# A copy moved from VectorE to ScalarE, and new orders at three places of an attention and expert-FFN kernel

## The chip, the cores and the metric

The kernel runs on one core of one Trainium2 chip. The metric is the device time of one execution in microseconds (us); three runs of the kernel before gave 432.37, 432.66 and 435.8 us. TensorE (PE in the profile) multiplies matrices, VectorE (DVE) and ScalarE (ACT) do element-wise work, GpSimd (POOL) does some of it and issues DMAs, and SyncE (SP) only issues DMAs.

## The reference, cut to what matters

One layer: 16-head cross-attention of 256 queries on 1601 keys, for 4 batches, then a mixture of 8 experts of which each token uses two. All arithmetic is float32.

```python
xn = layernorm(x)                                  # 4 x 256 x 128
q, k, v = xn @ Wq + bq, ctx @ Wk + bk, ctx @ Wv + bv   # 16 heads of 8
scores = einsum('bhqd,bhkd->bhqk', q, k) / sqrt(128) + mask * -1e9
x = x + (softmax(scores) @ v) @ Wo + bo
xn = layernorm(x)
gate = top2(softmax-weights of l2norm(xn @ Wp.T) @ l2norm(sim).T)
x = x + sum over e of gate[e] * (gelu(xn @ W1[e] + b1[e]) @ W2[e] + b2[e])
```

## The kernel before, in words

Scores are computed transposed: 128 keys on the partitions, 4 heads x 256 queries along the free axis. A batch has 4 head groups of 13 key tiles (the last with 65 keys), so 52 **slots**; the 4 batches have 208 slots, numbered g. In each slot TensorE computes one tile of scores into one of two PSUM tensors (`scores`, L793), VectorE adds the mask and writes the tile to one of 9 buffers (`add_mask`, L1320), and ScalarE takes the exponential in place, two slots later in its own order (`exps`, L1010, EXP_LAG). In even slots TensorE multiplies finished tiles with the values (`values`, L844), which sums over a head group's 13 tiles in the single PSUM tensor `pv`, with a column of ones for the softmax sums.

When a head group is complete, **take_values** copies `pv` (128 x 256) to the SBUF tile `osum`. It stands in slots 7, 19, 33 and 45 of a batch (slot 7 belongs to the group of the batch before), 15 times in the slots and once behind them. TensorE's next `values` start a new sum in the same `pv`, and so wait for the copy; the step `oT` transposes `osum`, and VectorE divides by the sums.

All other small work is a list of **steps** (kind, batch, part) written by hand with the slot at which each stands: `ctxT`, `kT` and `v` make the next batch's keys and values, `maskT` transposes the masks, `shift` a bound on the scores, `onT`, `wo`, `xnT`, `gate`, `combT` and `b2` lead from the attention to the experts. Each step is a matmul or transpose on TensorE into one of three PSUM tensors (`misc` and two `ffn`, later `misc` alone) and a reader on ScalarE or VectorE. Up and down projections of the experts of the batch before, **units**, stand in slots too. Unit n waits until unit n-2 has been read. ScalarE runs four gelus in slots 26 and 2 (`GELU_SLOTS`): there its order is one exponential, a table load, four gelus, a table load, and the exponentials of the slots that follow. Behind slot 207 the last steps (`after`) and units run with nothing else: this is the last stretch, where `normalise` scales the second layer norm and `judge` (L1326 to L1329) tests the softmax sums.

Every engine runs its instructions strictly in the written order. SyncE's queue, from the end of batch b's slots to batch b+1: `stack_keys(b+1, 0)` (12 DMAs, after GpSimd has split the keys), `load_ctx(b+2)` (4 DMAs), `place_shift(b+1)` (3 DMAs), `load_mask(b+1, ...)` (2 DMAs, the masks of slots 10 to 12), and 36 DMAs for the other head groups. Slot 0 of batch b+1 holds the step `maskT` part 5 and then the batch's first scores, which wait for the keys and the shift.

Of the kernel before, what the change touches and what calls it, by code (L numbers as in the profile page):

```python
# [45 lines left out]
COMBINE_SLOT = 25  # L46
MIXED_SLOTS = [29, 29, 31, 31, 33, 33, 35, 35, 37, 37, 39, 39, 41, 43, 45, 47]
DOWN_SLOTS = [57, 57, 59, 59, 61, 61, 63, 63]
SOON_SLOTS = [23, 26, 28, 30, 36]
BUFFERS = 9  # L50
WARM = 8
FILL = {("kT", 3): 4, ("maskT", 0): 8, ("shift", 0): 2, ("v", 0): 2, ("maskT", 1): 2, ("maskT", 2): 6}
# [4 lines left out]
def layer(nc, x, ctx_kv, mask, Wq, bq, Wk, bk, Wv, bv, Wo, bo, Wp, sim, temp, W1, b1, W2, b2, out):  # L57
# [34 lines left out]

    first_batch = [(2, "maskT", 0, 3), (3, "maskT", 0, 4), (4, "maskT", 0, 5), (6, "maskT", 0, 6),
                   (5, "xnT0", 0, 1), (9, "xnT0", 0, 2), (11, "q", 0, 1), (13, "q", 0, 2),
                   (29, "simT", 0, 0), (31, "WpT", 0, 0), (33, "WpSim", 0, 0)]
    during = [(0, "maskT", 0, 5), (2, "maskT", 0, 6), (3, "v", 0, 1), (6, "v", 0, 2), (8, "v", 0, 3), (9, "oT", -1, 3),
              (10, "ctxT", 1, 0), (11, "onT", -1, 0), (12, "ctxT", 1, 1), (13, "wo", -1, 0), (14, "ctxT", 1, 2),
              (15, "ctxT", 1, 3), (16, "kT", 1, 0), (17, "kT", 1, 1), (18, "xnT", -1, 0), (19, "gate", -1, 0),
# [68 lines left out]
    with ExitStack() as ctx:  # L167
# [97 lines left out]
        def attempt(ctx, exact):  # L265
# [155 lines left out]
            def _(sp):  # L421
# [25 lines left out]
                def stack_keys(b, hg):  # L447
                    if b > 0 or hg > 0:

                        sp.wait_ge(ksplit_done, b + 1)  # L450
                    if b > 0:

                        sp.wait_ge(scored, (b - 1) * SLOTS + (hg + 1) * NCH)
                    for kp in range(PARTS):
                        if b == 0 and hg == 0:

                            sp.wait_ge(*((k0_done, NK4), (k1_done, NK4), (ksplit_done, 1))[kp])
                        if b == 0 and hg == 0 and kp == PARTS - 1:
                            continue
                        times = PARTS - kp  # L460
                        for head in range(HG * hg, HG * hg + HG):
                            pair, a = head // 2, head % 2
                            row = RT * a + ROW0[kp]
                            sp.dma_start(kstack[row:row + times * HD, pair, :],
                                         each_row(kpart[kp][head * HD:(head + 1) * HD, :], times)
                                         ).then_inc(ks_in[hg], 16)
# [30 lines left out]
                for b in range(B):  # L497
                    if b == 0:
                        load_mask(2, 0, SOON)
                        sp.dma_start(w1[:, :, :], W1.rearrange("e d f -> d e f")).then_inc(w1_in, 16)  # L500

                        sp.wait_ge(qabs_done, 2)
                        sp.dma_start(w2[:, :, :], W2.rearrange("e (c p) d -> p (e c) d", p=P)).then_inc(w2_in, 16)
                    if b + 1 < B:
                        if b < 2:
                            load_mask((1, 3)[b], 0, MB)
                        stack_keys(b + 1, 0)
                        if b + 2 < B:
                            load_ctx(b + 2)
                        place_shift(b + 1)  # L510
                        load_mask(b + 1, MB, NM2)
                        stack_keys(b + 1, 1)
                        stack_keys(b + 1, 2)
                        stack_keys(b + 1, 3)
                    if b > 0:
                        sp.wait_ge(result_ready, b)
                        sp.dma_start(out[b - 1].rearrange("(t p) d -> p t d", p=P),
                                     xs[:, (b - 1) * TT:b * TT, :]).then_inc(out_done, 16)
# [146 lines left out]
            def _(pe):  # L665
# [250 lines left out]
                for g in values_left:  # L916
                    values(g)
                for n in range(first_after, len(steps) - 1):
                    if steps[n][0] == "combT":

                        for unit in mixed[:2]:
                            ffn_unit(B - 1, unit)
                    misc_step(n, *steps[n])
                    for unit in late_at.get(steps[n][0], []):
                        ffn_unit(B - 2, unit)
                    if steps[n][0] == "gate":
                        for unit in first_half:
                            ffn_unit(B - 1, unit)
                for unit in mixed[2:] + last_half:
                    if unit == last_half[0]:  # L930
                        misc_step(len(steps) - 1, *steps[-1])
                    ffn_unit(B - 1, unit)
# [3 lines left out]
            def _(act):  # L936
# [61 lines left out]
                def stack_last_parts():  # L998

                    act.wait_ge(ksplit_done, 1)  # L1000
                    for head in range(HG):
# [2 lines left out]
                        act.dma_start(kstack[row:row + HD, pair, :],  # L1004
                                       kpart[PARTS - 1][head * HD:(head + 1) * HD, :]).then_inc(ks_in[0], 16)

                def exps(g):
                    k = KEYS[g % NCH]
                    act.wait_ge(masked_done, g + 1)
                    nc.scalar.activation(tiles[0:k, g % NB, :], tiles[0:k, g % NB, :], ACT.Exp).then_inc(exp_done, 1)  # L1010
# [36 lines left out]
                for b in range(B):  # L1047
                    for slot in range(SLOTS):

                        for step in at_slot[b, slot]:  # L1050
                            misc_step(*step)
                        if b * SLOTS + slot >= EXP_LAG:
                            exps(b * SLOTS + slot - EXP_LAG)
                        for fb, unit in units_in(b, slot):
                            if reader[place[unit]] == "pre_act":
                                hidden(fb, unit)
                        for h, gelu_slot in enumerate(GELU_SLOTS):
                            fb = b - 1 - gelu_slot // SLOTS
                            if slot == gelu_slot % SLOTS and fb >= 0:
                                for e in range(HALF):  # L1060
                                    gelu(fb, h, e)
# [17 lines left out]
            def _(dve):  # L1079
# [376 lines left out]
                for b in range(B):  # L1456
                    for slot in range(SLOTS):
                        g = b * SLOTS + slot
                        if g in taken_at:
                            take_values(taken_at[g])  # L1460
                        if b == 0 or slot % 2 == 0:
                            for step in at_slot[b, slot]:
                                misc_step(*step)
# [28 lines left out]
                            take_unit(fb, unit)  # L1492
                take_values(B * HG - 1)
                for n in range(first_after, len(steps) - 1):
                    if steps[n][0] == "xnT":
                        normalise(B - 1)
                    if steps[n][0] == "b2":
                        judge()
                    if steps[n][0] == "combT":

                        between = [lambda: choose(B - 1, 0), lambda: choose(B - 1, 1), lambda: combine(B - 1)]
                        for unit in first_half:
                            take_unit(B - 1, unit)
                            if unit[3] == 0 and unit[2] < len(between):
                                between[unit[2]]()
                    misc_step(n, *steps[n])
                    for unit in late_at.get(steps[n][0], []):
                        take_unit(B - 2, unit)
                for unit in mixed + last_half:
                    if unit == last_half[0]:  # L1510
                        misc_step(len(steps) - 1, *steps[-1])
                    take_unit(B - 1, unit)
# [41 lines left out]
```

## Time and profile before

| | us |
|---|---|
| median of three runs | 432.66 |
| the profiled execution | 433.99 |
| its span | 429.1 |
| busy in it: TensorE, VectorE, ScalarE | 386.4, 357.5, 313.2 |

The profiled execution took 433.99 us, of which the span of its instructions is 429.1 us and 4.9 us lie around it. Its own time is 1.33 us above the median of the runs. Times in the profile count from the start of the span. "Idle before, <- who" names the engine's idle time ahead of an instruction and what ended it.

### The profile page before, as it was taken

Reading aid. Unit: us, or ns where it says so; the run is one execution under the profiler, and the core shown is the slowest. Engines: PE = TensorE matmul, PEld = TensorE weight load, DVE = VectorE, ACT = ScalarE, POOL = GpSimd, SP = SyncE. Lnnn points to the kernel's source line nnn. Section 1 sums busy time; section 2 is a strip of 40 time slices with the busy share of each in tenths; the row PEclk is TensorE's granted clock in tenths of the full one; section 3 lists DMA queues with packets and bytes.
Section 4 is the critical chain, followed back from the end, with each engine's and each line's share of the span. In section 5 each row is a group of like instructions: output and inputs, shape, how many; then the busy total and the mean of one; then the engine's idle time right before and its main releaser. Section 6 shows DMA issues by size and latency. Waiting matters only on the chain. (4 is left out here: it accounts for less than half of the span.)

```text
span 429.1 us, 9665 instructions
## 1 busy us (share of the span) xinstructions
PE 386.4 (90%) x3758; PEld 227.7 (53%) x3758; DVE 357.5 (83%) x592; ACT 313.2 (73%) x405; POOL 85.5 (20%) x164
## 2 busy tenths in 40 slices
PE   7779978697899989999989989989979899988897
PEld 6555323233444655645744556546635565476786
DVE  4859899799899999988887999999899988935433
ACT  3428979497888797688968796779958996963342
POOL 6512052571201206503000207400001000001000
PEclk9988999699999999999999999999999999989899
DMA  6655489625435000254320000243300000000000
GB/s 151 187 143 131 78 243 308 223 52 141 102 76 158 2 2 1 42 132 109 72 41 0 2 2 3 49 85 69 64 15 2 2 2 0 5 0 14 0 0 14
DMA packets 25664, 29.16 MB, mean 68 GB/s; under 512 B 4374, under 2 KB 19724, under 8 KB 25620
## 3 DMA queue, kind: packets, MB, share of 16 engines
q1 hardware_dynamic: 23408, 24.99, 23.6%
q0 software_dynamic: 1680, 3.25, 3.0%
q8 instruction: 30, 0.49, 0.5%
q10 hardware_dynamic: 532, 0.32, 0.3%
q14 instruction: 14, 0.11, 0.1%
HBM read 16.61 MB, written 1.84 MB: 43 GB/s over the span
## 5 line engine op out<-in xcount | busy, mean ns | idle before, releaser
L1010 ACT ACTIVATE tiles<-tiles 128x1024 f32<-128x1024 f32 (+1 forms) x208 | 208.3, 1050 | 12.0 <-DVE tiles L1320 11.3
L1320 DVE TENSOR_TENSOR tiles<-score,maskT 128x1024 f32<-128x1024 f32 (+1 forms) x168 | 199.1, 1215 | 15.2 <-PE score L793 13.4
L844 PE MATMUL pv<-tiles,vals 128*9 128x256 f32 (+1 forms) x1664 | 110.4, 384 | 0.9 <-DVE osum L1380 0.8
L793 PE MATMUL score<-qstack,kstack 51*128 51x256 bf16 (+1 forms) x832 | 82.8, 279 | 16.2 <-DVE tiles L1320 16.1
L793 PEld LDWEIGHTS score<-qstack,kstack 51*128 51x128 bf16 (+1 forms) x832 | 24.8, 96 | 84.4 <-issue 40.9
L881 PE MATMUL ffn<-w,hid 128*128 128x128 f32 x512 | 67.4, 287 | 2.1 <-DVE xs L1406 1.4
L881 PEld LDWEIGHTS ffn<-w,hid 128*128 128x128 f32 x512 | 62.6, 199 | 6.8 <-issue 3.3
L871 PE MATMUL ffn<-xn2T,w 128*128 128x256 f32 x256 | 64.3, 390 | 0.5 <-DVE xs L1406 0.5
L844 PEld LDWEIGHTS pv<-tiles,vals 128*9 128x9 f32 (+1 forms) x1664 | 35.6, 90 | 45.8 <-issue 19.4
L1019 ACT ACTIVATE hid<-ffn,bias_cols 128x256 f32<-128x256 f32 x64 | 26.8, 469 | 34.3 <-PE ffn L871 33.0
L871 PEld LDWEIGHTS ffn<-xn2T,w 128*128 128x128 f32 x256 | 45.3, 190 | 11.9 <-issue 3.9
L1320 DVE TENSOR_TENSOR tiles<-score,mask_soon 128x1024 f32<-128x1024 f32 x40 | 47.9, 1216 | 2.9 <-PE score L793 2.3
L1406 DVE SCALAR_TENSOR_TENSOR xs<-ffn,comb,xs 128x128 f32<-128x128 f32 x64 | 22.3, 348 | 22.6 <-PE ffn L881 20.0
L1030 ACT ACTIVATE hid<-hid 128x1024 f32<-128x1024 f32 x32 | 31.8, 1048 | 0.8
L649 POOL TENSOR_TENSOR rstd<-var_eps,minus_half 128x2 f32<-128x2 f32 x4 | 2.8, 710 | 140.8 <-DVE var_eps L1239 140.8
L1389 DVE TENSOR_TENSOR hid<-ffn,bias_cols 128x512 f32<-128x512 f32 x32 | 21.9, 685 | 4.9 <-PE ffn L871 3.4
L603 POOL TENSOR_TENSOR kT<-kT,kpart 128x128 f32<-128x128 f32 (+1 forms) x39 | 14.9, 422 | 44.5 <-DVE ub L1142 44.5
L987 ACT ACTIVATE maskT<-misc 128x512 f32<-128x512 f32 (+1 forms) x13 | 7.3, 561 | 19.0 <-PE misc L721 18.9
L889 PE MATMUL pv<-ident 128*128 128x128 f32 x70 | 11.4, 317 | 5.2 <-DMA kstack<-kpart 3.0
L610 POOL TENSOR_TENSOR kpart<-kT,kpart 128x128 bf16<-128x128 f32 (+1 forms) x39 | 14.9, 421 | 0.2
L589 POOL DMA_DIRECT2D qstack<-q_three x12 | 7.3, 616 | 31.5 <-PE score L793 27.7
L889 PEld LDWEIGHTS pv<-ident 128*128 128x128 f32 x70 | 10.2, 225 | 5.7 <-issue 3.5
(205 smaller groups left out, 321.4 us busy)
## 6 DMA issues: line engine op xcount, KB each, us to landing
mask_nat<-in_mask_Bx1xSxS_ff_dram SPq DMA_DIRECT2D x24, 256.0 KB, 4.1
kstack<-kpart SPq DMA_DIRECT2D x64, 75.0 KB
kstack<-kpart SPq DMA_DIRECT2D x64, 50.0 KB
ctx_nat<-in_ctx_dram SPq DMA_DIRECT2D x12, 256.0 KB, 3.8
w<-in_L_ffn_W_dram SPq DMA_DIRECT2D x1, 2048.0 KB, 13.4
kstack<-kpart SPq DMA_DIRECT2D x60, 25.0 KB
q_three<-hid POOLq DMA_DIRECT2D x4, 192.0 KB, 3.9
qstack<-q_three POOLq DMA_DIRECT2D x8, 96.0 KB, 3.6
```

The lines of the kernel that those rows point to most:

```text
L603: last = nc.gpsimd.tensor_tensor(kT[:, piece], kT[:, piece], kpart[0][:, piece], ALU.subtract)
L793: last = nc.tensor.matmul(to[0:k, a * BANK + j * S:a * BANK + (j + 1) * S], kstack[rt, pair, ch * P:ch * P + k], qstack[rt, b % 2, pair], ...
L844: last = nc.tensor.matmul(pv[32 * j:32 * j + HD + 1, 0:S], vals[0:k, ch, 4 * hg + j, :], tiles[0:k, g % NB, at:at + S], start=(ch == 0), s ...
L871: last = nc.tensor.matmul(bank[:, j * S:(j + 1) * S], w1[:, h * HALF + e, c * P:(c + 1) * P], xn2T[:, :], start=True, stop=True)
L881: last = nc.tensor.matmul(bank[:, 0:D], hid[:, e * FC + c, part * P:(part + 1) * P], w2[:, (h * HALF + e) * FC + c, :], start=(c == 0), st ...
L889: nc.tensor.matmul(pv[:, S:S + P], ident[:, :], ident[:, :], start=True, stop=True)
L1010: nc.scalar.activation(tiles[0:k, g % NB, :], tiles[0:k, g % NB, :], ACT.Exp).then_inc(exp_done, 1)
L1019: last = nc.scalar.activation(hid[:, c, :], ffn[(b * UNITS + place[unit]) % 2][:, j * S:(j + 1) * S], ACT.Identity, bias=bias_cols[:, k:k ...
L1030: nc.scalar.activation(layer_e, layer_e, ACT.Gelu).then_inc(gelu_done, 1)
L1320: return nc.vector.tensor_tensor(tiles[0:k, buffer, :].rearrange("p (h s) -> p h s", h=4), scores[0:k, :].rearrange("p (h s) -> p h s", h= ...
L1389: nc.vector.tensor_tensor(hid[:, e * FC + 2 * part:e * FC + 2 * part + 2, :], ffn[(b * UNITS + place[unit]) % 2][:, :].rearrange("p (c s) ...
L1406: nc.vector.scalar_tensor_tensor(out=xs[:, n2, :], in0=ffn[n % 2][:, 0:D], scalar=comb[:, t, g_e:g_e + 1], in1=xs[:, n2, :], op0=ALU.mult, ...
```

## The change

Six edits:

1. `take_values` in the slots is done by ScalarE (`ACT.Copy`), behind the slot's exponential, and no more by VectorE. The sixteenth, behind slot 207, stays on VectorE.
2. SyncE's queue between two batches: masks and shift now stand ahead of the context of the batch after.
3. First batch: `maskT` (2, 4) goes from slot 36 to slot 34, `shift` (1) from 34 to 36, and `oT` (0, 1) from 35 to 37.
4. Last stretch, TensorE: `combT` stands ahead of the first two down units, and `b2` between these two.
5. Last stretch, VectorE: `normalise` stands behind the second of the four units of step `wo` instead of behind the fourth.
6. Last stretch, VectorE: `judge` moves from ahead of the `b2` addition to behind the first four down units, ahead of the first up unit of the second half.

```diff
-SOON_SLOTS = [23, 26, 28, 30, 36]
+SOON_SLOTS = [23, 26, 28, 30, 34]
-                   (29, "simT", 0, 0), (31, "WpT", 0, 0), (33, "WpSim", 0, 0)]
+                   (36, "shift", 1, 0), (37, "oT", 0, 1), (29, "simT", 0, 0), (31, "WpT", 0, 0), (33, "WpSim", 0, 0)]
...
                         stack_keys(b + 1, 0)
+                        load_mask(b + 1, MB, NM2)
+                        place_shift(b + 1)
                         if b + 2 < B:
                             load_ctx(b + 2)
-                        place_shift(b + 1)
-                        load_mask(b + 1, MB, NM2)
...
+                    misc_step(n, *steps[n])
                     if steps[n][0] == "combT":
-                        for unit in mixed[:2]:
-                            ffn_unit(B - 1, unit)
-                    misc_step(n, *steps[n])
+                        ffn_unit(B - 1, mixed[0])
...
-                for unit in mixed[2:] + last_half:
+                for unit in mixed[1:] + last_half:
...
+                def take_values(hgn):
+                    act.wait_ge(pv_done, (hgn + 1) * NCH)
+                    if hgn > 0:
+                        act.wait_ge(misc_full, number["oT", (hgn - 1) // HG, (hgn - 1) % HG] + 1)
+                    nc.scalar.activation(osum[:, :], pv[:, 0:S], ACT.Copy).then_inc(pv_taken, 1)
...
                         if b * SLOTS + slot >= EXP_LAG:
                             exps(b * SLOTS + slot - EXP_LAG)
+                        if b * SLOTS + slot in taken_at:
+                            take_values(taken_at[b * SLOTS + slot])
...
-                        if g in taken_at:
-                            take_values(taken_at[g])
...
-                    if steps[n][0] == "xnT":
-                        normalise(B - 1)
-                    if steps[n][0] == "b2":
-                        judge()
...
+                    for j, unit in enumerate(late_at.get(steps[n][0], [])):
+                        if steps[n][0] == "wo" and j == 2:
+                            normalise(B - 1)
                         take_unit(B - 2, unit)
                 for unit in mixed + last_half:
+                    if unit == mixed[4]:
+                        judge()
```

How it moves the instructions, at three places. First, ScalarE's order in slots 2 to 9 of batch 2, around the gelus (`hid<-hid`; `tiles<-tiles` are exponentials). Before:

```order
L1010 ACTIVATE tiles<-tiles 128x1024
L1030 ACT_TABLE_LOAD
L1030 ACTIVATE hid<-hid 128x1024 x4
L1010 ACT_TABLE_LOAD
L1010 ACTIVATE tiles<-tiles 128x1024 x7
L952 ACTIVATE ctxT<-misc 128x512
```

And now, ScalarE at the same place:

```order
L1017 ACTIVATE tiles<-tiles 128x1024
L1037 ACT_TABLE_LOAD
L1037 ACTIVATE hid<-hid 128x1024 x4
L1017 ACT_TABLE_LOAD
L1017 ACTIVATE tiles<-tiles 128x1024 x5
L1012 ACTIVATE osum<-pv 128x256
L1017 ACTIVATE tiles<-tiles 128x1024 x2
L951 ACTIVATE ctxT<-misc 128x512
```

The copy stands behind five exponentials that follow the gelus, and brings no table load of its own.

Second, TensorE in slots 34 to 38 of the first batch (`misc<-ub,negblk` is `shift`, `mask_nat` is `maskT`, `ident,osum` is `oT`):

```order
-L725 MATMUL misc<-ub,negblk 16x256
+L721 MATMUL misc<-ident,mask_nat 128x128 x4
 L793 MATMUL score<-qstack,kstack 128x256 x4
 L844 MATMUL pv<-tiles,vals 9x256 x12
+L793 MATMUL score<-qstack,kstack 128x256 x4
+L725 MATMUL ffn<-ub,negblk 16x256
+L793 MATMUL score<-qstack,kstack 128x256 x4
+L844 MATMUL pv<-tiles,vals 9x256 x8
 L738 MATMUL ffn<-ident,osum 128x128 x2
-L793 MATMUL score<-qstack,kstack 128x256 x4
-L721 MATMUL ffn<-ident,mask_nat 128x128 x4
```

The mask transposes and the shift have changed places, and `oT` stands two slots later.

Third, VectorE in the last stretch, from the combination weights' transpose on (`combT`, then L1326 to L1329 `judge`, L1257 the `b2` addition, L1406 down units). Before:

```order
L1250 COPY combT<-misc 8x256
L1326 TENSOR_SCALAR wq<-inverses 128x128
L1327 TENSOR_SCALAR inverses<-inverses 128x128
L1328 TENSOR_TENSOR inverses<-inverses,wq 128x128
L1329 TENSOR_REDUCE fine<-inverses 128x1
L1257 TENSOR_TENSOR xs<-xs,misc 128x256
L1406 SCALAR_TENSOR_TENSOR xs<-ffn,comb,xs 128x128 x4
L1389 TENSOR_TENSOR hid<-ffn,bias_cols 128x512
```

And now, VectorE at the same place:

```order
L1259 COPY combT<-misc 8x256
L1266 TENSOR_TENSOR xs<-xs,misc 128x256
L1415 SCALAR_TENSOR_TENSOR xs<-ffn,comb,xs 128x128 x4
L1335 TENSOR_SCALAR wq<-inverses 128x128
L1336 TENSOR_SCALAR inverses<-inverses 128x128
L1337 TENSOR_TENSOR inverses<-inverses,wq 128x128
L1338 TENSOR_REDUCE fine<-inverses 128x1
L1398 TENSOR_TENSOR hid<-ffn,bias_cols 128x512
```

The four instructions of `judge` have moved from ahead of the addition to ahead of the bias addition of the next up unit.

## Rows read from the trace of the kernel before

**Rows 1.** The page, part 1: busy us, share and instructions of each engine.
```profile
PE 386.4 (90%) x3758; PEld 227.7 (53%) x3758; DVE 357.5 (83%) x592; ACT 313.2 (73%) x405; POOL 85.5 (20%) x164
```

**Rows 2.** Busy time by stretch: PE, PEld, DVE, ACT, POOL, granted clock, DMA share, GB/s.
```profile
82.00:84.00 2.00, 2.00 (x24) 0.63 (x16) 0.96 (x1) 0.60 (x1) 2.00 (x7) 0.50 0.05 17
200.00:220.00 20.00, 20.00 (x218) 13.88 (x218) 17.16 (x27) 18.17 (x21) 0.00 (x0) 1.00 0.38 70
404.00:406.00 2.00, 1.97 (x9) 1.97 (x10) 0.35 (x1) 0.00 (x0) 0.00 (x0) 0.50 0.00 0
```

**Rows 3.** Timeline of SyncE's queue between batch 0 and batch 1: start, us, instruction.
```profile
91.79 9.08 SPq L464 DMA_DIRECT2D kstack<-kpart  x12
...
103.03 1.69 SPq L474 DMA_DIRECT2D qstack<-shift_part  x3
104.77 0.93 SPq L443 DMA_DIRECT2D mask_nat<-in_mask_Bx1xSxS_ff_dram  x2
```

**Rows 4.** Timeline of TensorE and VectorE at the start of batch 1.
```profile
107.82 0.63 PE L721 MATMUL ffn<-ident,mask_nat 128*128 128x128 f32 x4 [2.35 <-DMA mask_nat<-in_mask_Bx1xSxS_ff_dram]
...
108.82 4.79 DVE L1320 TENSOR_TENSOR tiles<-score,maskT 128x1024 f32<-128x1024 f32 x4 [1.83 <-PE score L793]
```

**Rows 5.** DMA issues: count, KB each, us from issue to landing.
```profile
mask_nat<-in_mask_Bx1xSxS_ff_dram SPq DMA_DIRECT2D x2, 256.0 KB, 2.8
...
out_dram<-xs SPq DMA_DIRECT2D x4, 128.0 KB, 1.8
```

**Rows 6.** Timeline of TensorE in slot 34 of batch 0.
```profile
80.12 1.01 PE L725 MATMUL misc<-ub,negblk 128*16 128x256 f32 x2 [1.43 <-DVE ub L1142]
81.60 2.75 PE L844 MATMUL pv<-tiles,vals 128*9 128x256 f32 x24
```

**Rows 7.** Instructions on the tile osum: ns min/median/max, first to last start.
```profile
L1380 DVE COPY osum<-pv x16: 410/414/425, 59.0 to 377.4; 128x256 f32<-128x256 f32 x16
...
L990 ACT ACTIVATE osum<-misc x3: 384/387/387, 215.7 to 383.0; 128x256 f32<-128x256 f32 x3
```

**Rows 8.** Timeline: exponentials behind the gelus, a copy, TensorE's next values; batches 2 and 3.
```profile
206.56 6.74 ACT L1010 ACTIVATE tiles<-tiles 128x1024 f32<-128x1024 f32 x7
...
207.30 0.41 DVE L1380 COPY osum<-pv 128x256 f32<-128x256 f32 x1
207.63 1.21 DVE L1320 TENSOR_TENSOR tiles<-score,mask_soon 128x1024 f32<-128x1024 f32 x1
...
209.17 1.48 PE L844 MATMUL pv<-tiles,vals 128*9 128x256 f32 x24
...
299.68 7.68 ACT L1010 ACTIVATE tiles<-tiles 128x1024 f32<-128x1024 f32 x8
...
302.29 1.48 PE L844 MATMUL pv<-tiles,vals 128*9 128x256 f32 x24
...
342.02 6.74 ACT L1010 ACTIVATE tiles<-tiles 65x1024 f32<-65x1024 f32 x7
...
348.01 1.48 PE L844 MATMUL pv<-tiles,vals 128*9 128x256 f32 x24
```

**Rows 9.** Timeline of VectorE and TensorE around `normalise` in the last stretch.
```profile
388.82 0.72 DVE L1265 TENSOR_SCALAR onat<-xs,moments,rstd 128x128 f32<-128x128 f32 x2
...
389.69 0.41 PE L756 MATMUL misc<-ident,onat 128*128 128x128 f32 x2 [1.17 <-DVE onat L1265]
```

**Rows 10.** Timeline of VectorE and TensorE around `judge` and `b2`.
```profile
402.09 0.20 DVE L1326 TENSOR_SCALAR wq<-inverses 128x128 f32<-128x128 f32 x1
...
402.31 0.68 PE L769 MATMUL misc<-b_rows,combT 8*128 8x128 f32 x4 [0.59 <-DVE combT L1250]
...
403.12 0.41 DVE L1257 TENSOR_TENSOR xs<-xs,misc 128x256 f32<-128x256 f32 x1
...
404.03 3.41 PE L881 MATMUL ffn<-w,hid 128*128 128x128 f32 x16 [1.04 <-DVE xs L1406]
...
408.34 0.69 DVE L1389 TENSOR_TENSOR hid<-ffn,bias_cols 128x512 f32<-128x512 f32 x1 [0.51 <-PE ffn L871]
```

More of the change, by code:

```diff
@@ L1506, in _ @@
                     misc_step(n, *steps[n])
-                    for unit in late_at.get(steps[n][0], []):
+                    for j, unit in enumerate(late_at.get(steps[n][0], [])):
+                        if steps[n][0] == "wo" and j == 2:
+                            normalise(B - 1)
                         take_unit(B - 2, unit)
                 for unit in mixed + last_half:
+                    if unit == mixed[4]:
+                        judge()
                     if unit == last_half[0]:
```

## The prediction, made before the changed kernel had run

> **What bounds the kernel now.** I read the page's busy shares first, then the busy time in stretches of 20 us, then who waited for whom, and then the timeline at each place that the diff touches. By the shares TensorE leads with 386.4 us, VectorE has 357.5 and ScalarE 313.2 [rows 1]. The stretches show that no engine is the bound throughout: from 200 to 220 us TensorE is busy for all 20.00 us and VectorE for 17.16 [rows 2], while in other stretches TensorE waits for VectorE's mask additions. ScalarE's 73% hides what matters here: its exponentials come in a steady row, and in slots 2 and 26 of a batch four gelus and two table loads put it seven us behind. TensorE feels nothing of that now, since nine buffers lie between. What the change does to this lag is the main question. Three other places where TensorE stands idle are touched: the start of batch 1, slot 34 of batch 0, and two places in the last stretch.
>
> **Start of batch 1.** Before, SyncE issues keys (91.79, 9.08 us), context, shift (103.03) and masks (104.77) [rows 3]. TensorE's `maskT` waits 2.35 us, until 107.82, for the masks, and VectorE's first mask addition of the batch starts at 108.82 after 1.83 us idle [rows 4]. In the new queue the masks are issued from 100.9 and the shift from 101.9 to 103.5. The masks land about 3 us after the start of their issue, as before (104.77 to 107.82), so at 104.0. For the landing of the 8 KB shifts no row speaks; nearest are 1.8 us (output) and 2.8 us (masks) [rows 5]. With the last shift issued at 103.0 this is 104.8 to 105.8. Now, everything up to SyncE's keys hangs on VectorE's key bound, for which TensorE waits until 80.12 [rows 6], and one removed copy ahead of it (the first, at 59.0 [rows 7]) brings it forward by 0.33. The first scores then start at 104.5 to 105.5 instead of 108.38 (0.56 behind 107.82): a gain of 2.9 to 3.9; I take **-3.4**. The rest of the machine must be there in time. It is: in slot 34 TensorE stood 1.43 us for the shift's operand, and the clock then was at half speed (0.50 for 82 to 84 us), so that 24 value matmuls took 2.75 us [rows 2, 6] where they take 1.48 [rows 8]. Edit 3 takes that wait away, worth some 2.5 us if the clock stays up, and that would be lost if SyncE's chain did not end later in any case. So edit 3 is costed at nothing by itself; it is the cover of the -3.4. The context, now issued about 2.4 us later, is needed ten slots on. The 36 key DMAs behind it start when they did. At the next two boundaries no wait for masks or shift shows; 0 there.
>
> **VectorE's copies go.** Fifteen of the sixteen copies of 414 ns leave VectorE [rows 7]; the next mask addition starts 0.33 us after such a copy does (207.30 and 207.63 [rows 8]), so 5.0 us of VectorE's time. They count only where VectorE is what TensorE waits for. I followed the fifteen: at slots 19, 33 and 45 of batch 0 the boundary's chain swallows them (0.33 of it is in the -3.4); at slot 7 of batch 1 and around slot 45 of batches 2 and 3 the additions are back to back and the next score waits; at the others TensorE arrives later anyway. Bounds are 0 and -5.0; I take three times 0.3, **-0.9**, since most of these places look like the stretch of rows 2.
>
> **ScalarE's copies come.** One costs about 0.39 (387 ns for the same size from PSUM [rows 7]). The wait is what counts. In its order the copy stands behind the exponential of two slots before, and TensorE's next `values`, and all behind it in TensorE's queue, the scores among it, wait for the copy. Slot 7 of batch 2: five exponentials must run behind the second table load. They start at 206.56, seven of them last 6.74 us, which is a pitch of 0.95, so the fifth ends at 206.56 + 4 x 0.95 + 1.05 = 211.40; the copy adds 0.29 to that, as neighbours overlap by 0.1. TensorE started these `values` at 209.17 [rows 8] and now can at 211.72: 2.55 later. Batch 3 is the same: 299.68 gives 304.85, against 302.29: 2.55. Both lie where TensorE is full, and VectorE has but one tile of scores to work on, so nothing catches up: **+5.1**. Slot 33 of batch 3: the seventh exponential ends at 348.76, the copy at 349.05, `values` started at 348.01 [rows 8]: **+1.1**. Slot 33 of batches 1 and 2 and the others by the same reading are in time, or late by 0.15 to 0.25 at three places: **+0.5**.
>
> For the pure price of the copy the Trainium skill has it on the side of the change: "Perfetto Trace Analysis", section "Optimizing Scalar/DVE Operations", puts a ScalarE access to PSUM at about 51 ns against 125 on VectorE, and says that offloading to ScalarE may make sense when VectorE is saturated. The trace agrees with the sign (387 against 414 ns). By that page alone the sum would be that of the first rival below.
>
> **The clock in these two stalls.** After TensorE's 1.43 us wait in slot 34 and its 0.59 and 1.04 us in the last stretch the granted clock is 0.50 [rows 2, 6, 10], the lower level of 1.2 GHz. A stall of 2.55 us is longer than either, though one of 2.35 us at 105.4 left the clock alone [rows 4]. A fall costs 2.75 - 1.48 = 1.27 for 24 value matmuls. It may cost nothing, or twice that if it lasts as long as the one in slot 34. I take one such loss for each stall: **+2.5**, bounds 0 and +6.8.
>
> **Last stretch.** `normalise` runs at 388.82, behind the read of step `wo`'s last unit, though nothing else that it needs is missing by then. It moves ahead into VectorE's idle time, and `xnT` no longer waits 1.17 us [rows 9]: **-1.2**. `combT` ahead of the down units: its copy hides behind a down unit, so the 0.59 goes. `b2`'s addition no longer stands behind `judge` and both units, so the 1.04 goes too [rows 10], and 0.1 of a bank wait: **-1.75**. `judge` takes 1.03 (402.09 to 403.12). It now stands ahead of the up unit's bias addition at 408.34, where VectorE has 0.51 idle, and TensorE's next down unit waits for this: **+0.55**. In front of 404 TensorE stood, and the clock fell to 0.50 behind it [rows 2, 10]; sixteen down matmuls took 3.41. Without those waits I expect it to stay up: **-1.25**, bounds 0 and -1.3.
>
> **The sum** against the profiled execution: -3.4 - 0.9 + 5.1 + 1.1 + 0.5 + 2.5 - 1.2 - 1.75 + 0.55 - 1.25 = +1.25, so 433.99 + 1.25 = 435.2. The profiled execution lay 1.33 above the median, so 433.9 us for a median.
>
> **Rivals.** (A) Faster: ScalarE has room and VectorE is the bound. Then all 5.0 us count and no stall comes: -3.4 - 5.0 - 2.4 - 1.25 = -12, a median of 420.6. VectorE's 83% and 16 us of waits for it speak for that; the five exponentials behind the gelus speak against it. It needs these to run earlier, and nothing moves them. Chance 0.10, with its halfway forms. (B) As forecast, but the clock stays up in both stalls, as it did after 2.35 us: 431.4. Chance 0.20. (C) Slower: the clock falls in both stalls and stays down twice as long, since the waiting goes on into the next stretch, as in slot 34. At half speed 6.8 us lose up to 3.4 each, so +6.8 in place of +2.5: 438.2. It decides for slower as soon as the two falls together cost more than 5.6. Chance 0.12. (D) The batch 1 gain does not come, because the shift lands as late as the masks did, behind these in the same queue: 433.9 + 3.4 = 437.3. Chance 0.08. The forecast keeps 0.50.
>
> **How the numbers follow.** One per cent, about what a measurement of this kernel tells from no change, is 4.3 us: faster is below 428.3, slower above 437.0. The forecast's own spread is about 2 us to either side. Faster is A and a remainder of B, 0.12; slower is C, half of D and the upper edge of the forecast, 0.18; within 1% is 0.70. The range from 428.5 to 438.2 leaves out most of A and the far end of C.
>
> **What the new profile would show.** ScalarE's copy at slot 7 of batches 2 and 3 about 15.4 us behind the batch's first scores, and TensorE's `values` waiting 2.5 us on it; if these waits are under 1 us, the main term is wrong. A granted clock of 0.50 just behind them, or not, tells forecast from B and C. The first scores of batch 1 near 105, waiting for the shift's DMA and no longer for the masks; if it is at 108 again, D holds. No half clock near slot 34. In the last stretch no TensorE wait over 0.3 us before the first up unit, then one of about 0.9 at the bias addition behind `judge`. The forecast is most at risk where I let delays add one to one: if VectorE or ScalarE used a stall to get ahead, less of the 5.1 would remain.

## The result, and the profile after

The changed kernel took a median of 428.5 us in six runs (427.41 to 431.62), against 434.47 for six runs of the kernel before (432.37 to 437.35). The ratio is 0.987, 95% interval 0.9821 to 0.992: 1.3% faster. The prediction was 433.9 us and no change. The time lies on the lower edge of its range, and the forecast that it would not move is wrong.

The profiled execution took 428.13 us with a span of 426.7, against 433.99 and 429.1 before. So 2.4 us of the 5.9 between the two lie in the span, and 3.4 lie outside of it: 4.9 us lay around the span before, 1.5 lie around it now. The prediction's sum took that part as fixed. (The medians, spans and ratios of the table below leave out runs that fell in a slower state of the chip, four of `copy_only` and two of `vector_spares`.)

The busy times first, as in [rows 1]: VectorE has 3.8 us less, ScalarE 3.6 more, and TensorE, whose work is the same, 3.6 less. Most of that is half clock that is gone: the granted clock was 0.50 for 20.4 us of the span before and for 13.6 us now.

```profile
PE 382.8 (90%) x3758; PEld 224.9 (53%) x3758; DVE 353.7 (83%) x577; ACT 316.8 (74%) x420; POOL 85.5 (20%) x164
```

SyncE's queue between batches 0 and 1 and TensorE's wait for the masks answer to [rows 3, 4]. Masks are issued from 100.53, the shift from 101.53. The wait for the masks is 0.50 us instead of 2.35, and the first scores of batch 1 start at 104.69 instead of 108.38. Before, TensorE:

```profile
108.38 0.39 PE L793 MATMUL score<-qstack,kstack 51*128 51x256 bf16 x4
```

And now, SyncE and TensorE:

```profile
100.53 0.95 SPq L443 DMA_DIRECT2D mask_nat<-in_mask_Bx1xSxS_ff_dram  x2
...
101.53 1.70 SPq L474 DMA_DIRECT2D qstack<-shift_part  x3
...
103.37 1.21 DVE L1329 TENSOR_TENSOR tiles<-score,maskT 65x1024 f32<-65x1024 f32 x1
...
103.56 0.63 PE L721 MATMUL ffn<-ident,mask_nat 128*128 128x128 f32 x4 [0.50 <-DMA mask_nat<-in_mask_Bx1xSxS_ff_dram]
...
104.69 0.39 PE L793 MATMUL score<-qstack,kstack 51*128 51x256 bf16 x4 [0.51 <-DVE tiles L1329]
```

The last wait, 0.51 us ahead of the first scores, is put down to the mask addition that ended at 104.58, but that is the one of slot 51. The scores of a slot need the addition of two slots before, since there are two score tensors, and that one ended at 102.42. What else they wait for is the shift, and the DMA records have the last of its landing at 104.45. So here the shift ends last.

ScalarE's copies and the waits on them answer to [rows 7, 8]. A copy takes 367 ns. At slot 7 of batches 2 and 3 TensorE waits 2.48 us for it, and at slot 33 of batch 3 0.92.

```profile
L1012 ACT ACTIVATE osum<-pv x15: 360/367/391, 57.8 to 370.4; 128x256 f32<-128x256 f32 x15
```

```profile
207.17 2.22 PE L844 MATMUL pv<-tiles,vals 128*9 128x256 f32 x24 [2.48 <-ACT osum L1012]
...
304.15 1.48 PE L844 MATMUL pv<-tiles,vals 128*9 128x256 f32 x24 [2.48 <-ACT osum L1012]
...
351.18 1.48 PE L844 MATMUL pv<-tiles,vals 128*9 128x256 f32 x24 [0.92 <-ACT osum L1012]
```

Behind the first of these waits the 24 matmuls took 2.22 us, behind the second 1.48. The busy time by stretch (columns as in [rows 2]) says why: the granted clock was 0.50 behind the first and 1.00 behind the second.

```profile
209.00:211.00 2.00, 2.00 (x14) 1.27 (x11) 1.02 (x1) 0.01 (x1) 0.00 (x0) 0.50 0.39 82
304.00:306.00 2.00, 1.84 (x29) 0.78 (x30) 0.00 (x0) 2.00 (x4) 0.00 (x0) 1.00 0.44 82
382.00:384.00 2.00, 1.53 (x14) 1.56 (x15) 0.69 (x3) 2.00 (x3) 0.00 (x0) 1.00 0.00 0
```

The third of these rows holds the first down units of the last stretch, which start at 382.46 and run at full clock. In the kernel before they start at 379.15, and most of them ran at half clock:

```profile
379.15 3.35 PE L881 MATMUL ffn<-w,hid 128*128 128x128 f32 x16 [0.79 <-ACT hid L1030]
...
380.00:382.00 2.00, 2.00 (x11) 2.00 (x11) 0.35 (x1) 1.85 (x2) 0.00 (x0) 0.50 0.00 0
```

The same sixteen matmuls now:

```profile
382.46 2.02 PE L881 MATMUL ffn<-w,hid 128*128 128x128 f32 x16 [0.79 <-ACT hid L1037]
```

One half-clock stretch that was expected to go is still there, the one near slot 34 of batch 0. It lasts 3.4 us from 78.1 on, where it lasted 6.8 from 79.2 on before, and the 24 value matmuls behind it take 2.04 us instead of 2.75 [rows 6]:

```profile
80.29 2.04 PE L844 MATMUL pv<-tiles,vals 128*9 128x256 f32 x24
```

The last stretch, for [rows 9, 10]: `normalise` runs ahead of the last two units of step `wo`, `xnT` (L756) waits for nothing, `combT` and `b2` lie between down units without a wait, and `judge` costs TensorE 0.35 us of waiting at the bias addition.

```profile
390.24 0.38 PE L756 MATMUL misc<-ident,onat 128*128 128x128 f32 x2
...
400.98 0.71 PE L769 MATMUL misc<-b_rows,combT 8*128 8x128 f32 x4
...
406.04 0.68 DVE L1398 TENSOR_TENSOR hid<-ffn,bias_cols 128x512 f32<-128x512 f32 x1
...
406.77 2.05 PE L881 MATMUL ffn<-w,hid 128*128 128x128 f32 x16 [0.35 <-DVE hid L1398]
```

Last, what lies behind the span. In the kernel before the DMA records hold four instruction fetches of 8 KB (beside one of 16 KB) that start within 0.6 us of the span's end, and a fifth of 8 KB that starts 4.0 us behind it. In the changed kernel the fifth is the only one missing. The last fetch of all ends 4.6 us behind the span before and 1.4 us behind it now, beside the 4.9 and 1.5 us around it. The DMA view of the stretch from 2 to 6 us behind the span's end, of the kernel before:

```profile
q14 instruction: 1, 0.01, 0.9%
```

And of the changed kernel, the same stretch:

```profile
DMA packets 0, 0.00 MB, mean 0 GB/s; under 512 B 0, under 2 KB 0, under 8 KB 0
```

### The profile page after: what moved, and what is told of

Its sections match the earlier page's. It is cut to its first block, busy times and chain, and to the rows that moved or that the text cites. A ratio compares the mean times of both kernels' runs of the same rounds, so it can differ in the third digit from the quotient of the medians.

```text
span 426.7 us, 9665 instructions
## 1 busy us (share of the span) xinstructions
PE 382.8 (90%) x3758; PEld 224.9 (53%) x3758; DVE 353.7 (83%) x577; ACT 316.8 (74%) x420; POOL 85.5 (20%) x164
## 4 chain that ended last, share of the span: by engine, by line
PE 50%; DVE 24%; ACT 13%; issue 9%; DMA 2%; ACTq 1%; DVEq 0%
DVE tiles L1329 14%; PE pv L844 14%; PE ffn L881 10%; PE ffn L871 10%; PE score L793 8%; ACT tiles L1017 7%; ACT hid L1037 3%; ACT L1037 1%; DMA kstack<-kpart 1%; PE misc L705 1%; PE misc L721 1%; DVE kmax L1142 1%; ACT L1017 1%; DVE xs L1415 1%; PE misc L738 1%
## 5 line engine op out<-in xcount | busy, mean ns | idle before, releaser
L1017 ACT ACTIVATE tiles<-tiles 128x1024 f32<-128x1024 f32 (+1 forms) x208 | 209.0, 1052 | 11.1 <-DVE tiles L1329 10.2
L1329 DVE TENSOR_TENSOR tiles<-score,maskT 128x1024 f32<-128x1024 f32 (+1 forms) x168 | 198.8, 1216 | 20.3 <-PE score L793 18.6
L881 PE MATMUL ffn<-w,hid 128*128 128x128 f32 x512 | 64.7, 280 | 1.5 <-ACT hid L1037 0.8
L881 PEld LDWEIGHTS ffn<-w,hid 128*128 128x128 f32 x512 | 60.2, 193 | 5.8 <-issue 3.5
L1329 DVE TENSOR_TENSOR tiles<-score,mask_soon 128x1024 f32<-128x1024 f32 x40 | 47.9, 1217 | 7.0 <-PE score L793 6.2
## 6 DMA issues: line engine op xcount, KB each, us to landing
w<-in_L_ffn_W_dram SPq DMA_DIRECT2D x1, 2048.0 KB, 13.6
```

The costliest lines, as they stand in the source:

```text
L881: last = nc.tensor.matmul(bank[:, 0:D], hid[:, e * FC + c, part * P:(part + 1) * P], w2[:, (h * HALF + e) * FC + c, :], start=(c == 0), st ...
L1329: return nc.vector.tensor_tensor(tiles[0:k, buffer, :].rearrange("p (h s) -> p h s", h=4), scores[0:k, :].rearrange("p (h s) -> p h s", h= ...
```

## Experiments

Fourteen kernels ran. "Span" is the median over a kernel's runs, "around" the median of time minus span. The runs of the kernel before beside them had a span of 429.0 (426.5 to 431.9) and 4.3 us around it in 20 runs of the first set; the later sets gave 428.5 to 430.5 and 4.4 to 4.5. Ratios are against those. The four sets ran at different times, so two kernels of different sets are best compared by their ratios.

| kernel | median us | ratio (95%) | span | around |
|---|---|---|---|---|
| before_again | 433.79 | 1.0012 (0.9978 to 1.0047) | 429.1 | 4.6 |
| copy_only | 436.52 | 1.0067 (1.002 to 1.0113) | 435.0 | 1.5 |
| orders_only | 427.33 | 0.984 (0.9786 to 0.9894) | 423.0 | 4.4 |
| late_on_vector | 422.4 | 0.9748 (0.97 to 0.9797) | 420.9 | 1.5 |
| sync_only | 430.15 | 0.9935 (0.9898 to 0.9972) | 425.8 | 4.6 |
| first_only | 439.11 | 1.0129 (1.0041 to 1.0218) | 434.6 | 4.5 |
| tail_only | 430.01 | 0.9892 (0.9812 to 0.9972) | 425.2 | 4.7 |
| copy_first | 424.18 | 0.9776 (0.9697 to 0.9854) | 422.7 | 1.5 |
| vector_spares | 431.88 | 0.9953 (0.9901 to 1.0006) | 427.5 | 4.6 |
| act_spares | 434.31 | 1.0046 (1.0012 to 1.008) | 429.9 | 4.5 |
| start_both | 428.85 | 0.989 (0.9833 to 0.9948) | 424.8 | 4.4 |
| both_mended | 421.46 | 0.9717 (0.9657 to 0.9778) | 419.6 | 1.5 |
| four_moved | 422.03 | 0.9708 (0.9668 to 0.9749) | 420.6 | 1.5 |
| eight_moved | 427.57 | 0.9836 (0.9729 to 0.9942) | 426.1 | 1.5 |

**Is the part around the span the kernel's own?** `before_again` is the kernel before, unchanged.

> The kernel before, unchanged. Its profiled execution took 433.99 us with a span of 429.1, so 4.9 us lay around the span; that of the changed kernel took 428.13 with 426.7, so 1.4. Theory A (the part around the span is this kernel's own): every run has its time some 5 us above its span, and half of the measured gain is something that the span does not show. Theory B (the part around it differs by the execution, not by the kernel): most runs have 1.5 to 2.5 us around the span, as those of the changed kernel have; the medians then differ because the spans of most runs are longer than 429.1, by clock falls that the profiled one was spared: spans of 430 to 433.

In its twelve runs 4.36 to 4.95 us lay around the span, in the six of the changed kernel 1.4 to 2.0. Theory A holds. Its spans (426.9 to 432.8, median 429.1) also show that the span of a single execution can lie 2 to 4 us from the median.

**The copy alone, the orders alone.** `copy_only` is edit 1, `orders_only` edits 2 to 6. The edit of the first:

```diff
+                        if b * SLOTS + slot in taken_at:
+                            take_values(taken_at[b * SLOTS + slot])     # ScalarE
...
-                        if g in taken_at:
-                            take_values(taken_at[g])
```

> The kernel before with edit 1 alone. Theory A (the edit costs, as its stalls in the changed kernel say): start of batch 1 moves by -0.33, later -0.9 in all, +2.55 at each of the two copies behind the gelus, +1.0 at slot 33 of batch 3, +0.4 at others, and 1.3 to 1.5 for each stall in which the clock falls: span +5.5 to +8 against the kernel before, ratio 1.010 to 1.018. Theory B (freeing VectorE is where the gain came from): the removed 5 us show, ratio 0.985 to 0.995.

> The changed kernel with edit 1 undone: all copies on VectorE, all other orders new. Theory A (the orders are the gain, the copy a loss): -3.4 at the start of batch 1 and -4.5 to -5.8 in the last stretch, no stall at the gelus: span 419 to 422, ratio 0.975 to 0.982. Theory B (the copy is the gain): the span stays above that of the changed kernel, at 427 or more, ratio over 0.99.

The span of `copy_only` is 6.0 longer than that of the kernel before, with the waits of 2.48, 2.48 and 0.91 us in its trace, as theory A says. Its ratio is only 1.0067, under the range expected, since 2.9 us went outside the span. `orders_only` has a span 6.0 shorter, with nothing gained around it. That is less than theory A forecast: its median span of 423.0 lies above the 419 to 422 expected, and its ratio of 0.984 above the 0.975 to 0.982. Neither kernel supports the view that the 5 us of busy time taken off VectorE are the gain.

**The late copies back on VectorE.**

```diff
-                        if b * SLOTS + slot in taken_at: 
+                        if taken_at.get(b * SLOTS + slot, 7) not in (7, 11, 13):
...
+                        if taken_at.get(g) in (7, 11, 13):
+                            take_values(taken_at[g])
```

> The changed kernel with three of the fifteen copies back on VectorE: slot 7 of batches 2 and 3 and slot 33 of batch 3, where ScalarE comes late by the gelus. Theory A: the stalls of 2.5, 2.5 and 1.0 us and the clock fall go, the 0.9 of removed VectorE time stays: span 419 to 421, about 0.6 below the kernel with the new orders alone, ratio 0.972 to 0.980. Theory B (VectorE's relief shows only once the stalls are gone): up to 4 us below the kernel with the orders alone, 416 to 418.

In the trace no wait for a ScalarE copy is longer than 0.34 us. The ratio is 0.9748 and the span 420.9, as theory A has it; theory B had 416 to 418. The distance to `orders_only` is 2.1 us of span, not the 0.6 expected, with spans of 420.4 to 426.0 in that kernel's six runs. Against the changed kernel the gain is 6 us.

**ScalarE's copy one exponential earlier.**

```diff
+                        if b * SLOTS + slot in taken_at:
+                            take_values(taken_at[b * SLOTS + slot])
                         if b * SLOTS + slot >= EXP_LAG:
                             exps(b * SLOTS + slot - EXP_LAG)
-                        if b * SLOTS + slot in taken_at:
-                            take_values(taken_at[b * SLOTS + slot])
```

> The changed kernel, with ScalarE's copy ahead of the slot's exponential instead of behind it: four exponentials behind the gelus ahead of it instead of five. Theory A (the stall is the copy's place in ScalarE's order): each of the two stalls of 2.5 shrinks by one pitch of 0.95 to 1.5, the one of 1.0 at slot 33 of batch 3 goes: span 426.7 - 2.9 = 423.8, or 422.4 where no clock fall follows. Theory B (ScalarE now waits for TensorE's sum at the copy, and its exponentials come late): the gain is eaten, span 426 or more.

The timeline of TensorE, first `values` behind the copy at slot 7 of batches 2 and 3:

```profile
206.36 1.48 PE L844 MATMUL pv<-tiles,vals 128*9 128x256 f32 x24 [1.53 <-ACT osum L1012]
```

```profile
300.83 1.48 PE L844 MATMUL pv<-tiles,vals 128*9 128x256 f32 x24 [1.53 <-ACT osum L1012]
```

Each wait is shorter by 2.48 - 1.53 = 0.95 us, one pitch of the exponentials [rows 8]; the one at slot 33 is gone. So the wait follows the copy's place in ScalarE's order, as theory A says. The profiled span is 422.7, near the 422.4 of the case without a clock fall.

**SyncE's queue alone, the first batch alone, both.** Edit 2, edit 3, and the two together.

> The kernel before with edit 2 alone (masks and shift ahead of the context in SyncE's queue). Theory A (the batch 1 start has two causes, and the first batch's orders are the cover): masks and shift land as in the changed kernel, near 103.5 and 104.7, but the last scores of batch 0 come at 105.0 as before, so the first scores of batch 1 come at about 106.5 and the gain is 1.5 to 2.3: span 426.8 to 427.6 with the clock as before. Theory B (edit 2 is the whole gain): 3.4, span 425.7.

> The kernel before with edit 3 alone (mask transposes in slot 34, shift in 36, oT in 37 of the first batch). Theory A (it gives TensorE 2 us up to slot 51, and the masks' and shift's DMAs take them back): slot 51 comes 2.0 to 2.4 earlier, the first scores of batch 1 at 108.0 to 108.4 as before, span within 0.4 of 429.1. Theory B (the time stays won): span 426.8.

> The kernel before with edits 2 and 3. Alone edit 2 brought the first scores of batch 1 from 108.38 to 105.93, and edit 3 alone brought slot 51 forward by 1.5 but not the first scores of batch 1. Theory A (they need one another): first scores at 104.8 to 105.0, TensorE's wait for masks under 0.6, no clock fall near 107: span 425.4 with the clock otherwise as before, median 1.0 below that of edit 2 alone. Theory B (SyncE's chain now ends last in any case, edit 3 adds nothing): 105.9 again, as edit 2 alone.

With edit 2 alone the last scores of batch 0 start at 104.98 (105.06 before) and the first of batch 1 at 105.94 instead of 108.38. With edit 3 alone slot 51 comes at 103.60, and TensorE then waits 3.26 us for the masks instead of 2.35. The timeline of `first_only`:

```profile
103.60 0.41 PE L793 MATMUL score<-qstack,kstack 51*65 51x256 bf16 x4
...
107.27 0.63 PE L721 MATMUL ffn<-ident,mask_nat 128*128 128x128 f32 x4 [3.26 <-DMA mask_nat<-in_mask_Bx1xSxS_ff_dram]
...
107.83 0.39 PE L793 MATMUL score<-qstack,kstack 51*128 51x256 bf16 x4
```

So 2.4 of the 3.7 us come without edit 3, a little more than the 1.5 to 2.3 of theory A and less than the 3.4 of B. (The median span of `sync_only`, 425.8, is what theory B expected, its profiled span of 427.2 what A did.) The slots that edit 3 gains run into the masks, as its theory A says: slot 51 comes 1.46 us earlier (2.0 to 2.4 expected) and the first scores, at 107.83, only 0.55. Something more shows. The span of `first_only` is not within 0.4 us of 429.1: the kernel is 1.3% slower, with a median span 6 us longer and mean clocks of 0.957 to 0.972 in its runs where the kernel before has 0.968 to 0.984. The profiled execution has the clock at 0.50 for 3.4 us from 108.2, right behind the longer wait. In the profiled executions of the six kernels with the old queue such a fall starts between 107.2 and 109.2 four times; in the ten with the new queue it never does. That the fall is the whole of these 6 us is not shown: only one of its four runs has a profile. `start_both` had first scores at 106.83 in its profiled execution, since the clock had been at 0.50 for 6.8 us from 58.8 on and all of batch 0 came 2 us later; from slot 51 to the first scores it took 0.96 us, and no wait for the masks is left. Its median is 1.3 us below that of `sync_only`; the intervals overlap, so that edit 3 adds 1 us on top of edit 2 is likely and not shown.

**The last stretch alone.** Edits 4 to 6.

> The kernel before with edits 4, 5 and 6 alone. Theory A (the waits that went are the gain): 1.3 by normalise, 3.3 by combT, b2 and the clock fall behind them, 0.4 back for judge: -4.2, and the clock fall at 379.6 stays as it was, since nothing ahead of it has changed: span 424.9, ratio 0.990. Theory B (the fall at 379.6 goes too, because its cause is in the last stretch): -5.5, span 423.6.

In its trace slot 207 comes 3.73 us later than before (a longer chain at batch 1, where TensorE waited 4.84 us for the masks, and two clock falls), and the end 0.60 us earlier: 4.3 us gained in the last stretch. The fall at its start is there (from 383.7 on). That fits theory A, and the median span of 425.2 fits the 424.9 it gives.

**Whose program makes the part around the span?** `vector_spares` is the changed kernel with fifteen one-element copies on VectorE, with the waits of those removed; `act_spares` the kernel before with fifteen such copies on ScalarE.

```diff
+                    nc.vector.tensor_copy(spare_one[0:1, 0:1], ident[0:1, 0:1]).then_inc(spare_done, 1)
```

```diff
+                    nc.scalar.activation(spare_one[0:1, 0:1], ident[0:1, 0:1], ACT.Copy).then_inc(spare_done, 1)
```

> The changed kernel with fifteen copies of one element added on VectorE, with the waits of the removed copies and at their places, so that VectorE's program is as long as before and ScalarE's as long as in the changed kernel. Up to here every kernel with all copies on VectorE had 4.3 to 4.7 us around its span and a fifth instruction fetch of 8 KB 3.5 us behind the span's end; every kernel with most copies on ScalarE had 1.5 and no such fetch. Theory A (the length of VectorE's program decides whether its way out needs that fetch): back to 4.4 around, total 430 to 433. Theory B (ScalarE's longer program decides): 1.5 stays, total 427 to 429. The span loses up to 1.5 by the small copies in either.

> The kernel before with fifteen one-element copies added on ScalarE at the places of edit 1, the real copies staying on VectorE: VectorE's program as long as before, ScalarE's as in the changed kernel. Theory A (VectorE's length decides): 4.4 around the span, as before. Theory B (ScalarE's length decides): 1.5 around, 3 us gained with no other effect on the order. The span in either 427 to 432.

4.6 and 4.5 us around. Making VectorE's program as long again as before brings the part back, as theory A says in both; making ScalarE's longer does nothing. The DMA view of the stretch from 2 to 6 us behind the span's end shows the fetch again, in `vector_spares`, 4.1 us behind the span's end; over the nine kernels that have it, it starts 3.7 to 4.2 us behind:

```profile
q14 instruction: 1, 0.01, 0.6%
```

**Proportion or boundary.** All new orders, and four or eight of the fifteen copies on ScalarE:

```diff
+                        if taken_at.get(b * SLOTS + slot, 99) < 4:
...
+                        if taken_at.get(g, 0) >= 4:       
```

> All new orders, and only the first four of the fifteen copies (batch 0's three and slot 7 of batch 1) on ScalarE, the other eleven on VectorE. None of the four lies behind gelus. Theory A (a block boundary: VectorE's way out either needs the further fetch or not, so a few instructions decide): around is either 4.4 or 1.5 and nothing between, here more likely 4.4 since seven or eleven more copies are still in VectorE's program. Theory B (the part around shrinks with each instruction removed): 4.4 - 4/15 x 2.9 = 3.6. The span in either 419.5 to 423.

> As the kernel with four copies moved, with eight moved: those up to slot 7 of batch 2, seven left on VectorE. Theory A (a boundary): around 4.4 or 1.5. Theory B (proportion): 2.9. The copy at slot 7 of batch 2 stalls TensorE by 2.5 us as in the changed kernel, so the span is 422 to 426.

1.5 in both: a boundary, theory A, though for four copies 4.4 had been held more likely. Four copies fewer on VectorE are enough to pass it. The program holds two versions of the layer, the fast one and the exact one behind it, and every edit of the copies changes both; in which of the two the length counts isn't shown. The view of the same stretch in `four_moved` has no fetch; it is the same line as that of the changed kernel above.

`eight_moved` differs from it by the copy at slot 7 of batch 2 and three others, and in its trace TensorE waits there again, with a clock fall behind:

```profile
208.16 1.94 PE L844 MATMUL pv<-tiles,vals 128*9 128x256 f32 x24 [2.48 <-ACT osum L1012]
```

**The best version.** `both_mended` has the copies of slot 7 of batches 2 and 3 on VectorE, the other thirteen on ScalarE ahead of the exponential.

> The changed kernel with the copies of slot 7 of batches 2 and 3 back on VectorE and the other thirteen on ScalarE ahead of the slot's exponential instead of behind it. Theory A (what is left of edit 1's waits goes): no wait of TensorE for a ScalarE copy over 0.2 us, span 420.4, some 0.5 below the kernel with three copies back on VectorE, around 1.5, ratio 0.972 to 0.976. Theory B (ScalarE blocked at the copy costs exponentials): span 422 or more.

No wait for a ScalarE copy is over 0.07 us in its trace. Its median span is 419.6 and its ratio 0.9717, at the lower edge of theory A; its profiled execution, at 422.0, had 20.4 us at half clock, that of `four_moved`, at 420.1, 10.2. `four_moved` (0.9708, from two runs) is as fast and the smaller edit. Both beat the changed kernel by 6 to 7 us, and which of them is better isn't shown.

## Why the prediction was wrong

Its sum was made against one profiled execution, so it can be laid beside the two traces term by term (us; negative is faster):

| term | forecast | in the traces |
|---|---|---|
| first scores of batch 1 | -3.4 | -3.7 |
| VectorE's copies gone | -0.9 | -1.0 |
| the two copies behind the gelus | +5.1 | +5.1 |
| clock falls in these stalls | +2.5 | +1.45 and 0 |
| slot 33 of batch 3 | +1.1 | +1.0 |
| other waits for the copy | +0.5 | +0.45 |
| clock at the start of the last stretch | not in it | -1.3 |
| `normalise` | -1.2 | -1.5 |
| `combT`, `b2`, and the clock behind | -3.0 | -3.3 |
| `judge` | +0.55 | +0.3 |
| around the span | 0 | -3.4 |
| sum | +1.25 | -5.9 |

These are differences of single executions; how far one such difference can be trusted is told by `before_again`. Forecast and traces lie 7.15 us apart: 3.4 by the part around the span, 2.35 by two clock terms, and 1.4 by small errors of the other terms, all to the same side.

**The failed step is the last one, from span to time.** "433.99 + 1.25 = 435.2" adds changes inside the span to a time that holds 4.9 us outside of it, and so puts the change of that part at nothing without a reason. It came to -3.4 us, and depended on VectorE's program. The prediction looked at moved copies only as busy time and waits. What the rows could have told: the kernel before had 4.9 us around its span, and nothing in the working asked what they were. With this term right the forecast would have been a median of 430.5, still 2 us too slow, by the clock and the small errors.

What makes the term: the fast version of the layer ends with a branch on the verdict over the second, exact version. The Trainium skill ("Runtime: NRT & Kernel Launch", section "Instruction fetch mechanics") says that a taken branch to a target outside the window that an engine holds forces a DMA fetch before execution goes on. The records agree in kind: four fetches of 8 KB at the span's end in each of the sixteen kernels with a profile, and a fifth 3.2 to 3.7 us behind them in the nine with the longer VectorE program and in no other. That the fifth goes with VectorE's program is shown by the pair of kernels with spare copies. Where in its program the boundary lies isn't, nor is it known that the fetch itself, and not something that comes with it, is the time; the two were together in every trace.

**The clock was the other.** Two terms missed by it, one by 1.05 us and one by 1.3. The second stall did not pull it down (rival B had this with 0.20 for both stalls); the same 2.48 us stall goes with a fall in three of seven cases: in the changed kernel one of two, in `copy_only` none of two, in `vector_spares` one of two, in `eight_moved` the only one. And the fall at 379.6 in the kernel before, in first down units that the change leaves as they were, did not come again; of the sixteen kernels with a profile ten show one that starts between 375 and 384, and six none. Such a term belongs in the range, not in the sum.

**The step to the median** took 1.33 us off, by three runs. With more runs the kernel before has medians of 433.7 to 435.0, so the profiled execution (433.99) had been an ordinary one.

**The other steps.** The stalls at the gelus were worked out as 2.55 us from four rows and came at 2.55 each, by the starts of the slots behind; that they add one to one was named as the greatest risk, and they did.

At the start of batch 1, that slots before the boundary had to come earlier for the -3.4 was right: `sync_only`, whose slot 51 comes as before, gained 2.4 at that place, and the other 1.2 of the 3.7 need two things earlier, slot 51 (102.65 instead of 104.98 in `sync_only`) and the landing of the shift (104.45 instead of 105.69). For slot 51 `first_only` shows 1.46 us by edit 3 and `copy_only` 0.61 by edit 1. How much of the 1.2 is edit 3's is not shown, as the profiled execution of `sync_only` ran 0.7 us late up to slot 33 by clock falls. That the first scores would wait for the shift was right as well; it lands at 104.45, a little ahead of the 104.8 to 105.8 worked out. Two signs did not come: the half clock near slot 34 is shorter and not gone, and `judge` costs a wait of 0.35 us where 0.9 was expected.

Rival A, by which VectorE's relief is the gain, falls with `copy_only`: slower, though VectorE is relieved of all fifteen copies. That the result was faster, as it said, was luck: the reason is not in it. A copy itself took 367 ns on ScalarE against 414 on VectorE, a difference of 0.05 us beside waits of 2.5. The Trainium skill gives about 51 against 125 ns for the access to PSUM in it ("Perfetto Trace Analysis", section "Optimizing Scalar/DVE Operations"); the traces agree with the sign, and it was of no weight. Rival D, shifts that land late behind the masks, did not come.

## What to carry to other kernels

When work moves from one engine to another, price it by its place in the new engine's order: here the same copy cost TensorE 0.34 us or nothing at twelve of fifteen places, 2.5 us at two behind the gelus and 0.9 at one, and putting back those three, or moving only the first four, doubled the gain of the whole change. Compare time minus span for both kernels before anything else; if it differs, look for instruction fetches behind the span's end, and count instructions per engine and not only their time. Hold the engine that a wait is put down to against what the code waits for: ahead of the first scores of batch 1 it was a DMA and not the mask addition named. Transfers on which a stage's start hangs go first in their queue, and an edit that only brings the work before them forward is worth nothing, or less, until they do.

## What the runs showed of the hardware

- The length of one engine's program can cost 3 us at once: medians of 4.3 to 4.7 us around the span in all kernels with fifteen copies, real or spare, in VectorE's slots (3.7 to 5.0 in single runs), 1.5 in all with at most eleven (1.4 to 2.1 in single runs). Four copies with their waits made the difference.
- Equal idle times of TensorE do not bring equal clocks: at the end of a wait of 2.48 us the granted clock was 0.50 (1.2 GHz) for 3.4 us in three cases and stayed at 1.00 (2.4 GHz) in four. In the two places where it can be read off, a fall of 3.4 us cost 1.3 and 1.45 us.
- Spans of one kernel vary with these falls: 426.5 us at a mean clock of 0.984 to 431.9 at 0.968 for the kernel before.
